# DLRM tower with two cross layers: another order of the first tiles, and z summed over k on ScalarE, one sample at a time

**Profiler page.** One profiled execution on the slowest core, in us unless ns is written; L12 is line 12 of the kernel. 1 busy time (PEld: TensorE's weight loads), 2 busy tenths in 40 slices (PEclk: granted clock), 3 DMA queues, 4 the chain that ended last, 5 costly groups with the idle time before them and its releaser, 6 DMA issues.

```text
span 879.9 us, 10102 instructions
## 1 busy us (share of the span) xinstructions
PE 854.8 (97%) x2971; PEld 559.8 (64%) x2971; DVE 820.8 (93%) x744; ACT 600.1 (68%) x734; POOL 759.9 (86%) x451
## 2 busy tenths in 40 slices
PE   2889999999999999999999999999999999999999
PEld 1246666666666666666666666666666666666664
DVE  2587999999999999999999999999999999999990
ACT  0256767777676777767677777767777767777752
POOL 6489999999999999999999999999999998877751
PEclk9879999999999999999999999999999999999999
DMA  6854668666766566667656757765576676655200
GB/s 193 205 135 122 184 184 224 181 188 170 191 177 162 156 160 180 169 183 187 165 142 168 188 147 195 186 170 158 142 189 180 161 191 172 166 145 155 54 1 0
DMA packets 130704, 141.33 MB, mean 161 GB/s; under 512 B 64358, under 2 KB 67686, under 8 KB 130207
## 3 DMA queue, kind: packets, MB, share of 16 engines
q1 hardware_dynamic: 122617, 136.91, 57.6%
q0 software_dynamic: 6144, 3.16, 2.7%
q10 hardware_dynamic: 1888, 0.62, 0.4%
HBM read 133.42 MB, written 10.26 MB: 163 GB/s over the span
## 4 chain that ended last, share of the span: by engine, by line
PE 95%; DMA 2%; DVE 1%; ACT 1%; POOL 1%; issue 0%; SPq 0%; DVEq 0%; ACTq 0%
PE acc L482 32%; PE acc L496 20%; PE acc L507 19%; PE acc L497 19%; PE acc L492 3%; DVE prod L653 1%; PE right L559 1%; DMA left<-x_dram 1%; DMA rows<-in_tables,idx 1%; POOL rows L423 1%; PE right L525 1%; PE pprod L567 0%; PE acc L567 0%; DVE pprod L644 0%; DMA idx_base<-in_bases 0%
## 5 line engine op out<-in xcount | busy, mean ns | idle before, releaser
L431 POOL TENSOR_TENSOR prod_lo<-prod,prod_hi 128x1024 fp32r<-128x1024 f32 x253 | 574.8, 2286 | 64.1 <-ACT prod_hi L711 61.9
L653 DVE TENSOR_TENSOR prod<-right,left 128x1024 f32<-128x1024 f32 x417 | 489.0, 1209 | 20.2 <-ACT right L702 9.8
L711 ACT CAST prod_hi<-prod 128x1024 fp32r<-128x1024 f32 x253 | 255.1, 1008 | 134.2 <-DVE prod L653 133.9
L482 PE MATMUL acc<-prod,w_full 128*128 128x512 f32 x656 | 310.6, 597 | 3.9 <-DVE prod L653 2.7
L496 PE MATMUL acc<-prod_hi,w_hi 128*128 128x512 f32 x733 | 303.2, 414 | 2.4 <-ACT prod_hi L711 2.4
L507 PE MATMUL acc<-prod_lo,w_hi 128*128 128x512 f32 x733 | 294.0, 479 | 0.0
L497 PE MATMUL acc<-prod_hi,w_lo 128*128 128x512 f32 x733 | 288.8, 394 | 0.0
L423 POOL DMA_INDIRECT rows<-in_tables,idx x192 | 184.4, 960 | 35.6 <-issue 27.8
L507 PEld LDWEIGHTS acc<-prod_lo,w_hi 128*128 128x128 f32 x733 | 138.6, 189 | 87.8 <-issue 68.4
L482 PEld LDWEIGHTS acc<-prod,w_full 128*128 128x128 f32 x656 | 124.3, 190 | 101.4 <-issue 86.8
L496 PEld LDWEIGHTS acc<-prod_hi,w_hi 128*128 128x128 f32 x733 | 138.1, 188 | 57.3 <-issue 17.1
(11 more groups left out here) (40 smaller groups left out, 95.1 us busy)
## 6 DMA issues: line engine op xcount, KB each, us to landing
left<-x_dram SPq DMA_DIRECT2D x190, 256.0 KB, 4.6
right_sb<-y_dram SPq DMA_DIRECT2D x124, 256.0 KB, 4.5
right_sb<-x_dram SPq DMA_DIRECT2D x93, 256.0 KB, 4.2
left<-x_dram SPq DMA_DIRECT2D x96, 80.0 KB
right_sb<-x_mix SPq DMA_DIRECT2D x93, 80.0 KB
y_dram<-y SPq DMA_DIRECT2D x31, 128.0 KB, 2.3
rows<-in_tables,idx POOLq DMA_INDIRECT x192, 4.1
x_dram<-x_sb SPq DMA_DIRECT2D x124, 24.0 KB
```

The costliest lines, as they stand in the source:

```text
L431: nc.gpsimd.tensor_tensor(prod_lo[:, n % SPLIT_RING, some], prod[:, RING_NO[s, j] % RING, some], prod_hi[:, n % SPLIT_RING, some].bitcast( ...
L482: last = nc.tensor.matmul(acc, w_full[:, 2 * n + e, :], prod[:, RING_NO[s, j] % RING, e, :], start=(starts(s, j) and e == 0), stop=(final( ...
L653: nc.vector.tensor_tensor(prod[:, n % RING], r, two, ALU.mult).then_inc(multiplied, 1)
L711: nc.scalar.copy(prod_hi[:, n % SPLIT_RING, some], src).then_inc(hi_ready, 1)
```

**Timings so far.**

| | before |
|---|---|
| time, median of 3 runs | 879.7 us (879.36 to 882.21) |
| profiled execution: time, span | 881.84 us, 879.9 us |
| TensorE matmul busy | 854.8 us (97%) |
| VectorE busy | 820.8 us (93%) |
| ScalarE busy | 600.1 us (68%) |
| GpSimd busy | 759.9 us (86%) |
| chain that ended last | PE 95%, DMA 2%, DVE 1%, ACT 1%, POOL 1% |
| granted TensorE clock, mean | 0.99 |

**Task.**

```python
e = stack([tbl_f[ids[:, f]] for f in range(48)], axis=1)       # 512 x 48 x 32, fp32
x0 = xk = transpose(e, (0, 2, 1))                              # b, k, f
for i, (W, b) in enumerate(((W0, b0), (W1, b1))):
    fv = xk.shape[2]                                           # 48, then 64
    cross = einsum('bkf,bkg->bkfg', x0, xk).reshape(512, 32, 48 * fv)
    z = relu(einsum('bkc,cd->bkd', cross, W) + b)              # d = 128
    if i != 1: xk, direct = split(z, 2, axis=2)
    else:      direct = z
    results.append(direct)
h = concatenate([concatenate(results, axis=2).sum(axis=1), dense_ctx], axis=1)
h = maximum(h @ W_top1 + b_top1, 0)
h = maximum(h @ W_top2 + b_top2, 0)
y = h @ W_top3
```

**Patch.** z is no longer drained in one instruction. ScalarE runs 16 activations for each tile, one per sample, over 32 columns that lie 16 apart in PSUM, each with accum_out, which writes the sum over k into the column of h_in. Four of them stand behind each of the pairs 3, 4, 5 and 6. VectorE's sum of z is gone; one more memset clears h_in before. TensorE waits for all 16 before pair 5, and at the end it waits for both sums before the first matmul of the top layers. In the first steps, some copies of the right operand, the transpose of tile 1 and the picks of two operands come at other places.

```diff
-ACT_RELU1 = 3
+ACT_RELU1 = {3: (0, 4), 4: (4, 8), 5: (8, 12), 6: (12, 16)}
-DVE_SUM1 = 9
-START_RIGHT = {(1, 2): (1, 10), (1, 3): (1, 10), (1, 0): (1, 10), (1, 1): (1, 4), (2, 0): (1, 13), (2, 1): (1, 14)}
-START_ROWS = {1: (0, 0), 2: (1, 5)}
+START_RIGHT = {(1, 3): (1, 6), (1, 0): (1, 8), (1, 2): (1, 9), (1, 1): (1, 10), (2, 0): (1, 13), (2, 1): (1, 14)}
+START_ROWS = {1: (0, 3), 2: (1, 5)}
-PICKED = {2: (0, 1), NGX: (1, 5), NGX + 1: (1, 5), NGX + 2: (1, 0), NGX + 3: (1, 0)}
+PICKED = {2: (0, 1), NGX: (1, 5), NGX + 1: (1, 5), NGX + 2: (1, 1), NGX + 3: (1, 1)}
...
                 if j == NP0 and s >= 2:
-                    pe.wait_ge(z_ready, s - 1)
+                    pe.wait_ge(z_summed, PART * (s - 1))
...
+            pe.wait_ge(summed0, TILES // 2)
+            pe.wait_ge(z_summed, PART * TILES)
             for c in range(2):
-                pe.wait_ge((summed0, summed1)[c], TILES // 2)
...
-            def sum1(pair):
-                dve.wait_ge(z_ready, 2 * pair + 2)
-                sum_over_k(z[:], pair, h_in[:, 1, :]).then_inc(summed1, 1)
...
-            def relu1(t):
+            def relu1(t, samples):
                 act.wait_ge(contracted, max(DONE[t + 1, j] for j in range(NP0, NP)))
-                if t >= 2:
-                    act.wait_ge(summed1, t // 2)
-                nc.scalar.activation(by_sample(z[:, t % 2, :]), by_k(acc1[:]), ACT.Relu, bias=bias1[:]) \
-                    .then_inc(z_ready, 1)
+                for b in range(*samples):
+                    n = PART * t + b
+                    if n >= Z_BUFS:
+                        act.wait_ge(z_summed, n - Z_BUFS + 1)
+                    nc.scalar.activation(z_one[:, n % Z_BUFS, :], acc1[:].rearrange("p (k b) -> p b k", k=K)[:, b, :],
+                                         ACT.Relu, bias=bias1[:], accum_out=h_in[:, 1, n:n + 1]).then_inc(z_summed, 1)
...
-                if j == ACT_RELU1 and s >= 2:
-                    relu1(s - 2)
+                if j in ACT_RELU1 and s >= 2:
+                    relu1(s - 2, ACT_RELU1[j])
...
-            relu1(TILES - 1)
+            relu1(TILES - 1, (0, PART))
```

More of the change, by code:

```diff
@@ L76 @@
 GATHERED_FIRST = 3
+Z_BUFS = 4
 LOW_LAG = 2
@@ L187, in build @@
         z = sb("z", [P, 2, COLS], F32)
+        z_one = sb("z_one", [P, Z_BUFS, K], F32)
         prod = sb("prod", [P, RING, 2, COLS], F32)
@@ L260, in build @@
         y_saved = sem("y_saved")
-        z_ready = sem("z_ready")
         summed0 = sem("summed0")
-        summed1 = sem("summed1")
+        z_summed = sem("z_summed")
+        z_zeroed = sem("z_zeroed")
         top_mm = sem("top_mm")
@@ L585, in _ @@
             nc.vector.memset(top1[:, 0, :], 0.0).then_inc(top_zeroed, 1)
+            nc.vector.memset(h_in[:, 1, :], 0.0).then_inc(z_zeroed, 1)
             dve.wait_ge(zeroed, 1)
@@ L677, in _ @@
                     sum0(s // 2 - 1)
-                if j == DVE_SUM1 and s % 2 == 1 and 3 <= s <= TILES:
-                    sum1((s - 3) // 2)
-            sum1(TILES // 2 - 1)
         @block.scalar
@@ L744, in _ @@
             act.wait_ge(bias_in, 16 * 2)
+            act.wait_ge(z_zeroed, 1)
             act.wait_ge(x_stored, 2)
```

**Effect.** Slower: a run takes 17.5% more time than it did.

| | before | after |
|---|---|---|
| time, median | 880.96 us (4 runs) | 1034.28 us (4 runs, 1033.51 to 1036.43) |
| ratio | | 1.1752, 95% interval 1.1728 to 1.1777 |
| profiled execution: time, span | 881.84, 879.9 us | 1036.43, 1034.3 us |
| TensorE matmul busy | 854.8 us (97%) | 906.9 us (88%) |
| VectorE busy | 820.8 us (93%) | 810.0 us (78%) |

What follows compares the result with a forecast made beforehand. The prediction took TensorE to bound the kernel, with the single bank acc1 deciding. It summed 880 + 136 (idle waits) + 30 (lower clock) = 1046, say 1045 us, with tail about +5 and start up to -5; range 955 to 1170 us.

Steps and rivals of the forecast that it cites:

- TensorE has no slack, and relieving VectorE gives back almost nothing: Whole kernel: TensorE waits only 2.7 us for VectorE's products, so removing VectorE's sum of z (19.4 us) gains almost nothing.
- The last of the 16 samples must end within 3.64 us of the bank's completion, with 2.44 us of other work ahead of it: ScalarE's drain of acc1 before pair 5: 16 activations would have to fit into 1.2 us, 75 ns each.
- A sample takes 0.35 us: Each of ScalarE's 16 activations per step: about 0.29 us, with the accumulator's write 0.35 us.
- The holding of the bank: TensorE's wait for acc1 before pair 5: 4.4 us idle in each of 31 steps, +136 us.
- The idle wait may lower the clock: TensorE behind each new stall: slow matmuls for some 4 us, 2 us a step, +60 us; half taken, +30 us.
- The tail, behind the last drain, adds about 5 us: End of the kernel: the first top matmuls now wait as well, about +5 us.
- The new start gives back up to 5 us: First steps: the new order at the start gives back up to 5 us.
- The other outcome that was considered: ScalarE's small activations overlap to under 75 ns each, no stall arises, about 873 us; chance of faster 0.05.

**Why the prediction was right in its mechanism, and which terms were mis-sized.**

The kernel went from 881 to 1034 us, and the main cause of these 153 us is that the PSUM bank acc1 is freed too late. There is one such bank; TensorE needs it again 3.64 us after ScalarE could first read it (412.42 to 416.06 us before). The single drain of the kernel before took 1.0 us of that. With 16 activations, and two casts and a copy between them, the drain ended 6.64 us after its start. TensorE, which had no spare time, stood idle for about 3.05 us in each step and 6.0 us in the last, 97.3 us in all. The steps grew by 106.5 us from this. A lower clock behind most of these waits (0.57 over the 4 us behind one of them) cost 44 us more.

Point by point:

- *TensorE has no slack, and relieving VectorE gives back almost nothing.* TensorE was on 95% of the chain of waits before. Right: VectorE's busy time fell by 11 us, and no run shows a gain from it.
- *The last of the 16 samples must end within 3.64 us of the bank's completion, with 2.44 us of other work ahead of it.* Right: the other work took 2.37 us. With the last eight samples moved from behind pairs 5 and 6 to behind pair 4, and nothing else, the idle time fell from 3.05 to 1.58 us, by the copy and the cast that this took out of the way, and the kernel took 946.6 us. With the bank freed by one drain and the 16 activations kept, on a copy in SBUF, the kernel took 908.4 us, although ScalarE was busier. So most of the loss is the bank. The 16 activations on top of the drain still cost 21 us in the steps (0.7 us a step, most likely by casts that come late) and 9.6 us in the tail.
- *A sample takes 0.35 us.* This term was mis-sized: a sample took 0.265 us from start to start. 16 x 0.265 + 2.44 - 3.64 is 3.04 us of idle time, not 4.4. The holding of the bank cost 106.5 us in the steps, where 136 were forecast. The forecast took 0.29 us for the activation and 0.06 us for its sum; from start to start the activation took 0.17 us and the reading of the sum 0.10 us. The 0.29 us came from the length of a record (0.26 us fixed, from one of 685 ns at 0.82 ns a column; by the two casts it names, 1055 less 622 ns for 512 columns, it is 0.85 ns a column, which changes 0.29 to 0.28). But records overlap on ScalarE: before, the drain of z had a record of 1.23 us and the next instruction started after 1.00 us. The forecast went by starts for the casts and not for the sample. That 3.04 meets the 3.05 us of the profile so closely is in part chance, for the sum leaves out the 0.24 us from the end of the last sample to TensorE's start (417.15 to 417.39), and the profile's idle time begins only with the end of the record before. The Trainium skill, ScalarE: Activation LUTs, section Rules for kernel authors, budgets about 0.3 us for an ACTIVATE with a bias operand and about 0.83 ns for an element, which would be an estimate of 0.33 us here. The mean record agrees (322 ns), but not the distance from start to start (265 ns), and that is what the bank waits for.
- *The idle wait may lower the clock: 2 us a step if it does each time, and half of that was taken, 30 us.* The mechanism was right and the discount wrong. The step was 1.65 us longer where it happened, and it happened behind 27 of 31 waits. With the wait filled by matmuls of zero weights no filled step was slow, and the kernel took 991.8 us, 42.5 less. The Trainium skill, TensorE: Matmul & The Clock Gate, section HAM oscillation, tells of a kernel whose TensorE comes back at the lower clock after the DMA wait of every iteration. The trace agrees for most waits of 3.05 us here (granted clock 0.57 behind one), which are waits for ScalarE, but not for four of the same length. With waits of 1.58 us the clock stayed at 1.00 behind every one but the last, of 4.50 us.
- *The tail, behind the last drain, adds about 5 us.* It added 6.65 us: 16 samples in a row instead of one drain, and the first matmuls of the top layers wait for them too (4.6 us).
- *The new start gives back up to 5 us.* The changed kernel's first z came 2.6 us earlier; the start alone, on the kernel before, measured 0.9996 (0.9983 to 1.0009), so nothing is shown.

The two large misses went opposite ways (136 against 106.5 us, 30 against 43.9). That the sum, 1045 us, stood within 11 us of 1034.28 is therefore partly luck; that the kernel would lose over 100 us by TensorE's waits for this bank is not. *The other outcome that was considered*, 75 ns a sample by overlap and so no wait of TensorE, didn't come about: the records of the samples overlap, but a sample still takes 265 ns.

**What to carry to other kernels.**

When a bank or buffer is reused, first find the time from the instruction that completes it to the one that needs it again, and count everything on the draining engine's queue in that time, the unrelated casts and copies as well as the drain. Free the bank with one wide instruction, and let what needs many small ones work on the copy. That is no gain by itself: here it left the kernel at 908.4 us, 28 us above the one that sums on VectorE, most likely because ScalarE also makes the casts that TensorE waits for. A repeated wait of a full TensorE can cost more than its own length: behind 3.05 us of idle time another 1.65 us went to the lower clock in most steps, while behind 1.58 us the clock was kept. When you price an instruction that will stand in a row of its like, take the distance from start to start, not the length of one record.

**What the runs showed of the hardware that was not expected.**

- An activation with a sum out is followed by an instruction of its own, ACTIVATION_READ_ACCUMULATOR, 240 ns by its mean record; it starts 0.17 us behind the activation, and the next activation 0.10 us behind it.
- A sample of 32 columns, 16 apart in PSUM, took 0.265 us from start to start, and one of 32 adjacent columns in SBUF 0.307 us, though by the mean records the one in PSUM is longer (322 and 240 ns against 310 and 188 ns). Which difference between the two does this was not tried.
- After waits of the same length, 3.05 and 3.06 us, the granted clock fell in one step and not in another. It was kept in every eighth step (2, 10, 18 and 26 of 31), and between these the fall came later from step to step: with the first matmul behind the wait at 175.10, over 1 us after TensorE had started again at 297.10. So the length of the wait alone doesn't decide; what else does stays open.
